# Reordering the stages of four images across one another in an attention-and-experts kernel

### What is the reference?

```python
h = group_norm(x)                                   # 32 groups
q, k, v = split(qkv_w @ h + qkv_b)
x = x + proj_w @ (v @ softmax(q.T @ k * C ** -0.5).T) + proj_b   # first attention, 1024 x 1024
t = tokens(x)
y = layernorm(t)
yn = y / (norm(y) + 1e-12)
t = t + softmax((yn @ yn.T) ** 2) @ y               # second attention, 1024 x 1024
z = layernorm(t)
shared = (silu(z @ shared_gate) * (z @ shared_up)) @ shared_down
combine = top 2 of softmax(z @ router), zeros elsewhere          # 8 experts
routed = sum over e of combine[e] * ((silu(z @ W_gate[e]) * (z @ W_up[e])) @ W_down[e])
out = t + shared + routed
```

### Which lines change?

On TensorE the order becomes: both first attentions of images 0 and 1, then in the steady part the first attention of n (with the last context tiles, the second norm and the router of n-2), the experts of n-2 with the turning of the cosine tokens of n-1 between their two halves, and the second attention of n-1. The queries and values of n+1 are computed inside the first attention of n, not among the experts. At the end the second attentions of images 2 and 3 are interleaved with each other, with the norm and router of image 2 within them, and the experts of image 2 run while the second norm of image 3 is computed. Tokens, normalised tokens and row sums have two buffers. In the split of h, the exact value moves from ScalarE to VectorE, the low part from GpSimd to VectorE (for image 3 it stays on GpSimd); the weighing of the hidden values of the second half moves from GpSimd to VectorE. The folding of the query weights waits for three loads and no longer for five, its results are read by ScalarE, and the queries start on half the columns.

The order of the slots, and the stages as TensorE issues them:

```diff
-        if n > 0 and t == T - 3:
-            uses.append((2, "normed2", n - 1))
-    return uses + ([(2, "router", n - 1), (2, "skip", n - 1)] if n > 0 else [(2, "groups", 1)])
+        if t == GROUPS_AT and n < LAST:
+            uses.append((2, "groups", n + 1))
+        if t == T - 2 and n == 1:
+            uses.append((0, "cosine", 0))
+        if t == T - 2 and n > 1:
+            uses.append((0, "normed2", n - 2))
+    if n < LAST:
+        uses.append((1, "query", n + 1))
+    if n > 1:
+        uses.append((0, "router", n - 2))
+    if n < LAST:
+        uses.append((2, "value", n + 1))
+    return uses
...
-for n in range(1, LAST):
-    USES += [*attention_uses(n), (0, "shared", n - 1), *expert_uses(n - 1, 0), (2, "combine", n - 1),
-             (2, "query", n + 1), *expert_uses(n - 1, 1), (2, "value", n + 1), *gram_uses(n)]
-    USES += [(2, "groups", n + 2)] if n + 2 < BATCH else []
...
+USES = [(2, "groups", 0), (0, "fold_queries", 0), (1, "fold_values", 0), (2, "query", 0), (1, "value", 0)]
+for n in range(2):
+    USES += attention_uses(n)
+USES += gram_uses(0, 0, T)
+for n in range(2, BATCH):
+    USES += [*attention_uses(n), (1, "skip", n - 2), (0, "shared", n - 2), *expert_uses(n - 2, 0), (2, "combine", n - 2),
+             (2, "cosine", n - 1), *expert_uses(n - 2, 1)]
+    if n < LAST:
+        USES += gram_uses(n - 1, 0, T)
+USES += [*gram_uses(LAST - 1, 0, 6), (2, "cosine", LAST), *gram_uses(LAST - 1, 6, T),
+         *gram_uses(LAST, 0, 6), (2, "normed2", LAST - 1), *gram_uses(LAST, 6, T), (2, "router", LAST - 1),
+         (2, "skip", LAST - 1), (0, "shared", LAST - 1), *expert_uses(LAST - 1, 0), (2, "combine", LAST - 1),
+         *expert_uses(LAST - 1, 1), (2, "normed2", LAST), (2, "router", LAST), (2, "skip", LAST), (0, "shared", LAST),
+         *expert_uses(LAST, 0), (2, "combine", LAST), *expert_uses(LAST, 1)]
...
             def attention(n):
                 for t in range(2):
                     scores(n, t)
-                    if n > 0:
-                        context_tile(n - 1, LATE + t)
+                    if n > 1:
+                        context_tile(n - 2, LATE + t)
                 for t in range(T):
                     turn_weights(n, t)
                     if t + 2 < T:
                         scores(n, t + 2)
-                    if t > 0 and t < T - 1:
+                    if t == GROUPS_AT and n < LAST:
+                        group_means(n + 1)
+                    if t == T - 2 and n == 1:
+                        for k in range(K):
+                            turn_cosine(0, k)
+                    if t == T - 2 and n > 1:
+                        turn_normed2(n - 2)
+                    if t > 0:
                         attend(n, t - 1)
-                    if n > 0 and t == T - 3:
-                        turn_normed2(n - 1)
-                if n == 0:
-                    group_means(1)
-                    attend(n, T - 2)
-                else:
-                    route(n - 1)
-                    attend(n, T - 2)
-                    turn_skip(n - 1)
+                if n < LAST:
+                    queries(n + 1)
+                if n > 1:
+                    route(n - 2)
                 attend(n, T - 1)
+                if n < LAST:
+                    project_values(n + 1)
+
+            def experts(n):
+                shared(n)
+                expert(n, 0, 0)
+                expert(n, 0, 1)
+                turn_combine(n)
+                expert(n, 0, 2)
+                expert(n, 0, 3)
+                if n < LAST - 1:
+                    for k in range(K):
+                        turn_cosine(n + 1, k)
+                for q in range(Q):
+                    expert(n, 1, q)
+
...
-            def steady(n):
-                attention(n)
-                shared(n - 1)
-                expert(n - 1, 0, 0)
-                turn_combine(n - 1)
-                for q in range(1, Q):
-                    expert(n - 1, 0, q)
-                queries(n + 1)
-                for q in range(2):
-                    expert(n - 1, 1, q)
-                project_values(n + 1)
-                for q in range(2, Q):
-                    expert(n - 1, 1, q)
-                for k in range(K):
-                    turn_cosine(n, k)
-                gram(n, 0)
-                gram(n, 1)
-                for k in range(K):
-                    shared_down_part(n - 1, k)
-                for k in range(K):
-                    down(n - 1, k)
-                gram(n, 2)
-                second_attention(n)
-
...
+            attention(0)
+            attention(1)
+            for t in range(AHEAD):
+                gram(0, t)
+            second_attention(0)
+
+            attention(2)
+            turn_skip(0)
+            experts(0)
+            for t in range(AHEAD - 1):
+                gram(1, t)
+            shared_downs(0)
+            for k in range(K):
+                down(0, k)
+            gram(1, AHEAD - 1)
+            second_attention(1)
...
+            gram(2, 2)
+            gram(2, 3)
+            context_tile(2, 0)
+            gram(2, 4)
+            context_tile(2, 1)
+            gram(2, 5)
+            context_tile(2, 2)
+            for k in range(K):
+                turn_cosine(3, k)
+            gram(2, 6)
+            context_tile(2, 3)
+            gram(2, 7)
+            context_tile(2, 4)
+            context_tile(2, 5)
+
+            context_tile(2, 6)
+            gram(3, 0)
+            context_tile(2, 7)
+            gram(3, 1)
+            gram(3, 2)
+            gram(3, 3)
+            context_tile(3, 0)
+            gram(3, 4)
+            context_tile(3, 1)
+            gram(3, 5)
+            context_tile(3, 2)
+            turn_normed2(2)
+            gram(3, 6)
+            context_tile(3, 3)
+            gram(3, 7)
+            context_tile(3, 4)
+            route(2)
+            context_tile(3, 5)
+            turn_skip(2)
+            context_tile(3, 6)
+            shared(2)
+            context_tile(3, 7)
+            expert(2, 0, 0)
+            expert(2, 0, 1)
+            turn_combine(2)
+            expert(2, 0, 2)
+            expert(2, 0, 3)
+            for q in range(Q):
+                expert(2, 1, q)
+            shared_downs(2)
+            down(2, 0)
+            turn_normed2(3)
+            down(2, 1)
+            route(3)
+            turn_skip(3)
+            experts(3)
+            shared_downs(3)
+            for k in range(K):
+                down(3, k)
```

The start, the split of h, and the hand-over inside the first attention:

```diff
+            def attention(n):
...
+                if n == 1:
+                    ln1_powers(0, 0, 1)
+                if n > 1:
+                    ln2_powers(n - 2, 0, 1)
+                if n < LAST:
+                    group_rstd(n + 1)
+                if n == LAST - 1:
+                    for k in range(K):
+                        h_lo_half(LAST, k)
+
+            def experts(n):
+                for q in range(Q):
+                    weigh(n, 0, q)
...
+            def load(dst, src, loaded):
+                eng.dma_start(dst, src).then_inc(loaded, 16)
+
+            load(qkv_sb, qkv_w.rearrange("(a o) c -> o a c", a=3), queries_loaded)
+            load(proj_sb, proj_w, queries_loaded)
+            load(bias_q[:, :], qkv_b[0:C].rearrange("(c a) -> c a", a=1), queries_loaded)
+            load(bias_v[:, :], qkv_b[2 * C:3 * C].rearrange("(c a) -> c a", a=1), biases_loaded)
+            load(proj_b_rows[:, :], proj_b.unsqueeze(0).broadcast_to([P, C]), biases_loaded)
 
             def copy(dst, src):
                 return eng.activation(dst, src, ACT.Copy)
+
+            def read_folded_queries():
+                slot, before = place(0, "fold_queries")
+                eng.wait_ge(slot_filled[slot], before + 1)
+                copy(projT, slots[slot][:, 0, 2 * C:3 * C]).then_inc(folded_read, 1)
+                eng.activation(qk_bias[:, :], slots[slot][:, 0, C:C + 1], ACT.Copy, scale=SCALE)
+                eng.activation(qk_hi[:, :], slots[slot][:, 0, 0:C], ACT.Copy, scale=SCALE).then_inc(qk_hi_done, 1)
 
...
-            def h_half(n, k):
+            def h_high(n, part, halves):
+                if n > 0:
+                    scored, before = place(n - 1, "scores", T - 1)
+                    eng.wait_ge(slot_filled[scored], before + 1)
                 eng.wait_ge(gn_step, GN_STEPS * (n + 1))
-                eng.wait_ge(image_loaded[k], 16 * (n + 1))
-                eng.activation(h_hi[:, cols(k)], image[:, cols(k)], ACT.Identity, scale=gn_scale[:, 0:1],
-                               bias=gn_shift[:, 0:1])
-                eng.activation(h_full[:, cols(k)], image[:, cols(k)], ACT.Identity, scale=gn_scale[:, 0:1],
-                               bias=gn_shift[:, 0:1]).then_inc(h_full_done, 1)
+                for k in halves:
+                    eng.wait_ge(image_loaded[k], 16 * (n + 1))
+                eng.activation(h_hi[:, part], image[:, part], ACT.Identity, scale=gn_scale[:, 0:1], bias=gn_shift[:, 0:1])\
```

(222 more changed lines are left out.)

460 lines of the change are left out of this document (135 added, 325 removed).

### Where does the old version spend its time?

The page is one execution under the profiler, slowest core; times in us unless marked ns, Lnnn a source line. Parts: engine busy times, 40 slices in busy tenths (PEclk is TensorE's granted clock), DMA queues, the critical chain, the costliest instruction groups (busy, mean ns, idle before and its releaser), DMA issues.

```text
span 432.3 us, 5748 instructions; the slowest of 8 cores (424.1 to 432.3 us)
## 1 busy us (share of the span) xinstructions
PE 376.0 (87%) x2237; PEld 315.5 (73%) x2237; DVE 211.5 (49%) x597; ACT 208.8 (48%) x286; POOL 78.6 (18%) x75
## 2 busy tenths in 40 slices
PE   0789846999996998999997988999997879997895
PEld 0679844799996875599996966499996758973761
DVE  2344463706672676205764576401665666036652
ACT  2265522674654535473653544475654437822430
POOL 3200050002001237002011218200011025012023
PEclk9999986899998899999998899999999999999899
DMA  6400011000000057100000037100000053001082
GB/s 145 113 0 2 2 54 43 2 0 2 2 1 0 2 104 192 49 2 0 2 1 2 1 69 178 39 11 2 1 2 0 2 112 86 0 2 49 4 161 84
DMA packets 12268, 16.41 MB, mean 38 GB/s; under 512 B 4112, under 2 KB 5584, under 8 KB 12240
## 3 DMA queue, kind: packets, MB, share of 16 engines
q1 hardware_dynamic: 11264, 15.71, 15.5%
q10 hardware_dynamic: 976, 0.33, 0.4%
HBM read 13.80 MB, written 2.23 MB: 37 GB/s over the span
## 4 chain that ended last, share of the span: by engine, by line
PE 73%; DVE 11%; ACT 6%; issue 5%; POOL 2%; DMA 2%; POOLq 0%; ACTq 0%; DVEq 0%
PE total L749 13%; PE total L718 12%; PE slot L648 8%; PE slot L649 7%; PE slot L651 7%; PE slot L705 7%; PE total L816 4%; PE slot L689 2%; PE slot L642 2%; DMA proj_b_rows<-in_L_conv_proj_b 2%; PE slot L644 2%; PE slot L643 2%; DVE x_lo L1023 1%; DVE shared_hidden L1036 1%; POOL hidden L374 1%
## 5 line engine op out<-in xcount | busy, mean ns | idle before, releaser
L718 PE MATMUL total<-values,e0T 128*128 128x128 f32 x512 | 67.9, 290 | 0.0
L718 PEld LDWEIGHTS total<-values,e0T 128*128 128x128 f32 x512 | 66.4, 206 | 1.7
L979 DVE TENSOR_REDUCE negmax<-slot 128x1 f32<-128x1024 f32 x32 | 39.2, 1225 | 56.7 <-PE slot L651 56.1
L749 PEld LDWEIGHTS total<-x,e 128*128 128x128 f32 x512 | 61.6, 192 | 2.2
L749 PE MATMUL total<-x,e 128*128 128x128 f32 x512 | 62.1, 275 | 0.0
L472 ACT ACTIVATE e<-slot,negmax 128x1024 f32<-128x1024 f32 x32 | 35.7, 1116 | 53.0 <-DVE negmax L979 52.6
L374 POOL TENSOR_TENSOR hidden<-hidden,combine_rows 128x512 f32<-128x512 f32 x28 | 36.6, 1330 | 71.5 <-DMA combine_rows<-combine_scratch 46.4
L485 ACT ACTIVATE e<-slot 128x1024 f32<-128x1024 f32 x32 | 32.6, 1018 | 35.2 <-PE slot L651 35.2
L467 ACT ACTIVATE e0T<-slot 128x1024 f32<-128x1024 f32 x32 | 32.8, 1025 | 21.2 <-PE slot L705 21.2
L705 PE MATMUL slot<-ident,e 128*128 128x128 f32 x256 | 34.2, 278 | 8.6 <-DVE x_lo L1023 7.4
L705 PEld LDWEIGHTS slot<-ident,e 128*128 128x128 f32 x256 | 29.7, 145 | 10.6 <-issue 8.9
(11 more groups left out here) (172 smaller groups left out, 608.7 us busy)
## 6 DMA issues: line engine op xcount, KB each, us to landing
combine_rows<-combine_scratch SPq DMA_DIRECT2D x32, 256.0 KB, 8.7
image<-in_x SPq DMA_DIRECT2D x8, 256.0 KB, 4.0
imageT<-in_x_tokens SPq DMA_DIRECT2D x4, 512.0 KB, 9.5
out<-result SPq DMA_DIRECT2D x8, 256.0 KB, 2.0
hidden<-in_L_ffn_W_gate SPq DMA_DIRECT2D x1, 256.0 KB, 8.5
hidden<-in_L_ffn_W_up SPq DMA_DIRECT2D x1, 256.0 KB, 8.7
routed_down<-in_L_ffn_W_down SPq DMA_DIRECT2D x4, 64.0 KB, 2.2
hidden<-in_L_conv_qkv_w ACTq DMA_DIRECT2D x1, 192.0 KB, 4.0
```

What stands on the lines that cost most here:

```text
L718: last = eng.matmul(total[k][:, tile(j)], e0T[:, t % 2, tile(m)], values[:, m, :], start=(m == 0), stop=(m == T - 1))
L749: last = eng.matmul(total[k][:, tile(j)], e1[:, t % RING, tile(i)], x1[:, t, :], start=False, stop=(t == T - 1 and j == TK - 1))
L979: eng.tensor_reduce(negmax[:, t:t + 1], whole(slot), AX.X, ALU.max, negate=True).then_inc(max_done, 1)
```

### How fast was the old version?

| | |
|---|---|
| median of 3 runs | 432.14 us (431.61 to 432.31) |
| profiled execution, its own time | 434.05 us |
| its span on the slowest core (core 3) | 432.3 us |
| spans of the 8 cores | 424.1 to 432.3 us |
| mean granted TensorE clock of core 3 | 0.963 |
| PE (TensorE matmul) busy | 376.0 us, 87% of the span |
| DVE (VectorE) busy | 211.5 us, 49% |
| ACT (ScalarE) busy | 208.8 us, 48% |
| POOL (GpSimd) busy | 78.6 us, 18% |
| chain that ended last, by engine | PE 73%, DVE 11%, ACT 6%, issue 5%, POOL 2%, DMA 2% |

### Faster or slower?

Faster: a run takes 8.3% less time than it did.

The changed kernel takes 396.63 us (median of 4 runs, 394.55 to 398.10) against 431.88 us (430.79 to 432.31) for the kernel before, 35.3 us less. The ratio is 0.9175 with a 95% interval of 0.9146 to 0.9204. Executions in which the cores of one die showed a lower clock than the others are left out of every comparison here.

A forecast was written before the change was run, and what follows sets the result against it. TensorE was taken to bound the kernel, busy 376.0 of 432.3 us. Gains of 4 (start), 20 (seams) and 4 (clock) less 1 (end) gave 27 us, so 405 us, range 397 to 417.

The forecast's parts named there:

- the clock: Three stretches with granted clock 0.91 to 0.94: about 12.8 us lost, of which closing the gaps should return a third, 4 us.
- the gaps at the seams: TensorE's idle time between stages, 31.7 us in the first-seam stretch and three mixed stages: 20 us of it should go.
- What was said to stay: Idle time expected to remain: pipeline fill, picks ahead of the shared hidden values, and new short waits for VectorE.
- The first seam: Before image 1's queries: its low part costs 6.1 us of wait, within a stretch with 13.8 us of TensorE idle time.
- The start: The fold's 4.1 us wait for the projection's bias rows goes, so image 0's queries start about 4 us earlier.
- The end: Last image's experts stand alone; GpSimd weighing a whole half before its sum starts may cost 1 us.
- The rival: Mixed stages: VectorE arrives last, gaps return in the experts, some 4 us added a stage, near 436 us; slower chance 0.03.

### Why was the prediction right or wrong?

It was forecast that the kernel gets faster, to 405 us with a range of 397 to 417. It came to 396.6 us, 0.4 us below the range. The direction and the places were right and the size was too small, because two terms of the sum were: the clock, put at a third without a reason, and the gaps at the seams.

**The main cause.** TensorE no longer stands idle at its seams, since it now has other matmuls to do ahead of nearly every reader of a tensor that is still being made. Over the eight cores its mean idle time fell by 27.9 us (54.6 to 26.7), and its mean busy time by 8.0 us (372.9 to 364.9) for the same 2237 matmuls, because the granted clock no longer falls there. On the slowest cores three waits that are gone make up 20.5 of the 26.2 us of idle time saved: for the low parts of the normed tokens (7.4 us), of the cosine tokens (7.0 us) and of image 1's h (6.1 us). No run puts the old order of the stages back, so its share is only what the parts that were undone leave over. With the moved work back on GpSimd the kernel took 399.9 us, with the fold waiting for all loads again 396.5 us and with the loads in their old order 397.1 us: together these are some 4 of the 35.3 us. The rest belongs to the order and to the smaller moves that came with it, such as the exact h on VectorE, which were not undone alone. The new order pays only with the hand-over inside the attention. With the split of h alone put behind the attention the kernel took 405.9 us, and with the group norm put there as well 413.8 us. These 17.2 us are what the new order would lose in three attentions; they are no share of the 35.3 us, as the kernel before waited for this split at image 1 only.

**The clock, the step that failed.** The forecast counted 12.8 us of lost clock in three stretches and said that "closing the gaps should return a third, 4 us". Two to three times as much came back: TensorE's busy time fell by 8.0 us over all cores, and by 11.6 us between the slowest cores of the two kernels. With matmuls of zeros put into the old kernel's gaps, and every wait kept, the clock of the low stretches rose from 0.91 and 0.94 to 1.00 and the kernel took 424.9 us instead of 432.4, 7.5 us from the clock alone. The third had no row behind it: in the old kernel the clock was 1.00 in the 35 us from 168 us on, in which TensorE was busy for 34.95 us, and 0.50 right behind the gap of 6.1 us. Not every gap costs clock: the last mixed stage of the old kernel had 7.5 us of idle time at 1.00. The forecast also left out the tail, where the clock was 0.94 and became 1.00. The Trainium skill, "TensorE: Matmul & The Clock Gate", section "What's actually happening", says that "the default state is throttled, and activity releases the throttle". By that rule the trace agrees: 512-column matmuls start 0.42 us apart behind a gap of 6.1 us (granted clock 0.50, the level of 1.2 GHz) and 0.23 us apart where the gap is filled or gone (1.00, the level of 2.4 GHz).

**The seams: right place, term too small.** 20 of 31.7 us of idle time were forecast to go. The stretches read for it ended ahead of the waits for the cosine tokens. Cut at the seams, idle time there fell from 35.4 to 12.2 us, by 23 us, on the slowest cores. Over all cores the start gave 2.7 us, the seams and the end 25.2 us and the clock 8.0 us, 35.9 us of span, where 4, 19 (20 less 1 at the end) and 4 were forecast. So the seams' term was too small by 3 us on one count and by some 6 on the other, as much as the clock's. What was said to stay did stay: the waits ahead of the shared hidden values (6.1 us in three) and new short waits for VectorE (3.0 us).

**The first seam: right place, wrong reading of its row.** The forecast took the 6.1 us as the price of the low part of image 1's h. They were the end of a chain of 10.2 us that began with the group means' matmul behind the last turning. With the low part and the weighing back on GpSimd the kernel took 399.9 us, 3.3 us more, and no wait for h returned. With the group norm and the split both put back late, TensorE waited at this seam for 1.8 us and not for 7.2, with as much work ahead of the queries (3.7 us of matmuls, at a lowered clock, for 3.8 before). The chain itself is shorter there, 4.6 us: image 0's cosine tokens no longer stand in it, the high part and the exact value are made at the same time on two engines, and the low part takes 1.29 us for 2.68. So the shorter chain closes most of this gap even when it starts late, and the early start closes the rest. How much each of these three shortenings gives was not measured alone.

**The start: right size in the median core, wrong cause.** The fold's wait of 4.1 us was forecast to bring the queries 4 us forward. They start 3.3 us earlier in the median core (11.9 for 15.2 us), and the first scores 3.5 us (17.3 for 20.8 us). But with that wait put back the kernel took 396.5 us, no more than without, and the first scores of the median core came only 1.1 us later. The 4.1 us were read on the slowest core; on the others this wait was 1.5 to 3.6 us. The kernel's time is that of its slowest core, and there idle time in the first 16 us fell only by 2.3 us (12.9 to 10.6), as the first image's statistics come at 9.2 us (7.2 us on the slowest core before). The old order of the loads alone gave 397.1 us, also not clearly more. Which part brought the start forward is not settled.

**The end: 1 us of loss was forecast.** TensorE waits 2.4 us in all for the weighing on GpSimd, where it waited 1.1 us before: 1.4 us just ahead of the tail, 1.0 us within it (0.77 + 0.25). So that cost came about as forecast on this core. Idle time in the tail as a whole still went from 7.9 to 7.2 us.

**The rival.** VectorE was to become the last to arrive. It does arrive last in places, as in the two waits of 1.5 us behind the experts, but the gaps did not come back at their old size. It was busy for 38.9 and 34.4 us of the two mixed stages of 61.1 us, and for 209.8 us in all (211.5 before).

### What carries over to other kernels?

Read a wait's row as the end of a chain: follow it back to the first small operation that could have been issued earlier, and move that. Look also at what else its engines do between the links. Here the chain behind the wait of 6.1 us took 10.2 us before and 4.6 us once nothing foreign stood in it, and that alone left 1.8 us of waits. In the new order, issuing the group means' matmul behind the attention and not inside it cost 7.9 us over three attentions (405.9 to 413.8), undoing the faster engine about 3.

When gaps of TensorE are closed, count most of the clock lost in the stretches around them as part of the gain, from the granted clock and from the busy time of equal matmuls: here 12.8 us were lost in three stretches and 8.0 us of busy time came back over all cores. Filling the gaps of the old kernel with matmuls that nobody reads measures this share by itself.

Before a run that undoes a piece of a change is counted as that piece's share, check that the kernel before paid at the same place. The late group norm cost 17.2 us, but 7.4 of its 9.2 us of waits came at images where the kernel before had none.

### What did the hardware show that was not expected?

- Matmuls of zeros into a free PSUM bank hold the clock through waits: 114 of them, 0.24 us each in the first seam, made the unchanged schedule 7.5 us faster (ratio 0.9831).
- A gap of 2.4 us brought the clock down only some of the times, 7 of 24: behind one the 16 matmuls of a tile took 3.17 us, behind an equal one on the same core 1.95 us. Three such pauses on each core cost 7.3 us of waiting and, on average over the cores, 3.4 us of busy time.
- Waits cost more than their length: 4.9 us of waits for the late split cost 9.3 us, and 9.2 us of them with the late group norm cost 17.2 us. Part of it is the clock, with mean busy time up by 2.9 and 7.9 us.
